# VectorE's sums and norms as single pieces over heads 1 to 13, four norms put off, and accumulating transfers for beta and the bias row

**Profile.** The page is one execution under the profiler, slowest core; times in us unless marked ns, Lnnn a source line. Parts: engine busy times, 40 slices in busy tenths (PEclk is TensorE's granted clock), DMA queues, the critical chain, the costliest instruction groups (busy, mean ns, idle before and its releaser), DMA issues.

```text
span 1081.4 us, 22515 instructions; the slowest of 8 cores (1074.6 to 1081.4 us)
## 1 busy us (share of the span) xinstructions
PE 1021.1 (94%) x9060; PEld 514.6 (48%) x9060; DVE 651.7 (60%) x829; ACT 519.0 (48%) x625; POOL 99.6 (9%) x137
## 2 busy tenths in 40 slices
PE   0889998899999999999998999999999999999998
PEld 0355645445555465555554444444444444444443
DVE  4645677656666667656446458435653334847976
ACT  1037977889999999999997960000000000000000
POOL 1200112100011110000111121011010100000000
PEclk9899999999999999999999999999999999999999
DMA  8996945453242522413366546554032222010033
GB/s 240 215 188 214 176 119 157 128 108 83 87 108 80 119 68 63 113 36 64 61 124 106 100 92 108 165 78 78 1 42 38 36 43 77 2 65 15 1 156 155
DMA packets 83192, 105.63 MB, mean 98 GB/s; under 512 B 51953, under 2 KB 56049, under 8 KB 83090
## 3 DMA queue, kind: packets, MB, share of 16 engines
q0 software_dynamic: 22272, 42.03, 21.6%
q1 hardware_dynamic: 57698, 62.15, 20.2%
q10 hardware_dynamic: 3120, 0.01, 0.2%
HBM read 101.90 MB, written 16.78 MB: 110 GB/s over the span
## 4 chain that ended last, share of the span: by engine, by line
PE 82%; DMA 7%; DVE 3%; DVEq 3%; issue 2%; ACT 1%; POOL 1%; ACTq 0%; SPq 0%; POOLq 0%
PE P L730 39%; PE P L668 12%; PE P L649 10%; PE P L575 9%; DMA wq_sb<-wq 4%; PE P L607 4%; PE P L586 4%; DMA mod<-wmod 2%; PE P L618 2%; ACT PT L505 1%; DVEq L912 1%; DVEq L895 1%; DVE mod L796 1%; PE P L611 1%; PE P L543 0%
## 5 line engine op out<-in xcount | busy, mean ns | idle before, releaser
L505 ACT ACTIVATE PT<-P 128x1024 bf16<-128x1024 f32 x512 | 492.1, 1024 | 100.2 <-PE P L651 88.7
L1095 DVE SCALAR_TENSOR_TENSOR facc<-P,wgate,facc 128x1024 bf16<-128x1024 f32 x88 | 112.9, 1283 | 139.0 <-PE P L730 137.6
L668 PEld LDWEIGHTS P<-Vt,PT 128*128 128x128 bf16 x4096 | 139.8, 98 | 118.2 <-issue 117.9
L668 PE MATMUL P<-Vt,PT 128*128 128x65 bf16 x4096 | 170.3, 194 | 9.2 <-DVE ct L896 8.6
L730 PE MATMUL P<-wv_sb,h2T 128*128 128x512 bf16 x512 | 112.1, 379 | 0.0
L730 PE MATMUL P<-wk_sb,h2T 128*128 128x512 bf16 x512 | 111.3, 379 | 0.0
L730 PE MATMUL P<-wo_sb,h2T 128*128 128x512 bf16 x512 | 110.8, 379 | 0.0
L730 PE MATMUL P<-wq_sb,h2T 128*128 128x512 bf16 x432 | 94.2, 379 | 0.0
L649 PE MATMUL P<-Qn,Kt 64*128 64x512 bf16 x256 | 82.4, 383 | 3.5 <-DVE Qx L867 1.9
L649 PE MATMUL P<-Qx,Kt 64*128 64x512 bf16 x256 | 82.2, 381 | 0.7 <-ACT PT L505 0.6
L651 PE MATMUL P<-Qx,Kt 64*128 64x512 bf16 x256 | 82.5, 383 | 0.0
(11 more groups left out here) (145 smaller groups left out, 918.8 us busy)
## 6 DMA issues: line engine op xcount, KB each, us to landing
mod<-wmod POOLq DMA_DIRECT2D x32, 512.0 KB, 4.8
xin<-x SPq DMA_DIRECT2D x16, 512.0 KB, 5.4
mod<-wmod SPq DMA_DIRECT2D x16, 512.0 KB, 9.9
xr<-x SPq DMA_DIRECT2D x16, 512.0 KB, 4.1
xnew<-xr SPq DMA_DIRECT2D x16, 512.0 KB, 2.6
wq_sb<-ew POOLq DMA_DIRECT2D x16, 256.0 KB, 6.1
wk_sb<-ew POOLq DMA_DIRECT2D x16, 256.0 KB, 5.9
wv_sb<-ew POOLq DMA_DIRECT2D x16, 256.0 KB, 6.7
```

The source lines that it names most:

```text
L505: q.activation(PT[n % 4][:, :], S[n % 3][:, :], AF.Exp, bias=-3.0, scale=0.125).then_inc(sem["exp_done"])
L668: mm = q.matmul(pv3[:, b, :], cols(PT[n % 4], 4 * i + b, 128), v4[:, h % 4, 2 * p + i, :], start=(p == 0 and i == 0 and b == 0), stop=(p = ...
L1095: q.scalar_tensor_tensor(acc, ps[:, :], w, acc, ALU.mult, ALU.add).then_inc(sem["job_free"])
```

**Old kernel.**

- time, median of 3 runs: 1085.68 us (1085.65 to 1086.0)
- profiled execution, slowest core: 1081.4 us (all cores: 1074.6 to 1081.4 us)
- TensorE busy: 1021.1 us, 94%
- VectorE busy: 651.7 us, 60%
- ScalarE busy: 519.0 us, 48%
- GpSimd busy: 99.6 us, 9%
- chain that ended last, TensorE's share: 82%

**Computes.**

```python
# x [8,2048,1024], c [8,1024], wmod [1024,6144]
sa, ca, ga, sb, cb, gb = split(silu(c) @ wmod)            # six rows per batch element
ga, gb = sign(g) * maximum(abs(g), 0.25)                  # each, sign(0) = +1
h = layernorm(x) * (1 + ca) + sa
Q, K, V = h @ wq + bq, h @ wk + bk, h @ wv + bv           # each reshaped to (B*16, 2048, 64)
ctx = softmax(Q @ K.T / 8) @ V                            # per (128-token) group
a = layernorm(ctx @ wo + bo + h) * gamma + beta
x = x + ga * a                                            # "xnew"
h = layernorm(x) * (1 + cb) + sb
g = softmax(h @ gate_w + gate_b); g = g * (g >= 0.1); g = g / sum(g)
x = x + gb * sum_e g[:, e] * (h @ expert_w[e] + expert_b[e])     # 8 experts
```

**Modification.** VectorE's pieces (`sum`, `stat`, `centre`, `scale`, `pre_*` for the norm after attention, `new_*` for the norm of xnew, the gate in four parts) are put in one order, and `side_steps` gives each the step at which it is run, from a table of costs and the steps at which units are due. The `new` norms of tiles 0 to 3 are done in heads 12 and 13 out of xnew, read back from DRAM into `xin`; `h2` gets a second buffer. The reductions M of rows 3, 4 and 5 stand in heads 4, 6 and 10. The product of `sel` with `borow`, which added the bias row to each output projection, stays for tile 0 alone; a unit R makes the broadcast row once, `bob`, and a GpSimd transfer with accumulation adds it into `hb` of each later tile. Beta times the gate is added to `xr` in the same way, and no longer by a GpSimd instruction; `BETGA` is float32 now. Transfers of rows, beta and bias go out in the order of `POOLED`.

```diff
             if h == 2:
-                u += [("M", 3, 0), ("M", 3, 1)]
+                u = [("R", 0, 0), ("R", 0, 1)] + u
+            if h == 4:
+                u = [("M", 3, 0), ("M", 3, 1)] + u
+            if h == 6:
+                u = [("M", 4, 0), ("M", 4, 1)] + u
+            if h == 10:
+                u += [("M", 5, 0), ("M", 5, 1)]
...
-        u += [("G", 0, 0), ("M", 5, 0), ("M", 5, 1), ("O", 13, 0), ("O", 13, 1)]
+        u += [("G", 0, 0), ("O", 13, 0), ("O", 13, 1)]
...
-SUMS = ([(0, s) for s in (13, 15, 17, 27, 29, 31)] + [(1, s) for s in (4, 6, 26, 28, 30)]
-        + [(2, s) for s in (2, 7, 9, 11, 13, 18, 20, 22, 26, 28)] + [(3, s) for s in (7, 9, 13)]
-        + [(4, 17), (4, 24)] + [(h, 24) for h in range(5, 11)])
...
+DEFERRED = 4
+TURNS = list(range(DEFERRED, 10)) + [0, 10, 1, 2, 11, 3] + list(range(12, NT))
+
+
+def side_lists():
+
+    side = {h: [] for h in range(NT)}
+    side[1] = [("stat", 4), ("stat", 5), ("centre", 4), ("scale", 4), ("clamp", 0), ("spread", 0),
+               ("centre", 5), ("scale", 5), ("clamp", 1), ("spread", 1), ("sum", 24), ("sum", 25)]
+    side[2] = [("pre_stat", 0), ("sum", 26), ("pre_centre", 0), ("pre_scale", 0), ("sum", 27),
+               ("sum", 28), ("stat", 6), ("stat", 7), ("sum", 29)]
+    side[3] = [("pre_stat", 1), ("sum", 30), ("pre_centre", 1), ("pre_scale", 1), ("centre", 6),
+               ("scale", 6), ("centre", 7), ("scale", 7), ("sum", 31), ("sum", 32)]
+    for h in range(4, NT):
+        t = h - 2
+        g = h // 2 + 2
+        work = [("pre_stat", t), ("pre_centre", t), ("pre_scale", t)]
+        if h == 14:
+            work = [("pre_stat", t), ("gate_max", 0), ("pre_centre", t), ("pre_scale", t),
+                    ("gate_sum", 0), ("gate_keep", 0), ("gate_part", 0)]
+        more = {4: (33, 34, 35, 36), 5: (37, 38, 39), 6: (40, 41), 7: (42, 43), 8: (44, 45), 9: (46, 47)}
+        if h in (12, 13):
+            a = 2 * (h - 12)
+            work = [("new_stat", a), ("pre_stat", t), ("new_centre", a), ("new_scale", a),
+                    ("pre_centre", t), ("pre_scale", t), ("new_stat", t), ("new_stat", a + 1),
+                    ("new_centre", t), ("new_scale", t), ("new_centre", a + 1), ("new_scale", a + 1)]
+        if g <= LAST and h % 2 == 1:
+            work += [(w, i) for i in (2 * g, 2 * g + 1) for w in ("centre", "scale")]
+        if t >= DEFERRED and h not in (12, 13):
+            work += [("new_stat", t), ("new_centre", t), ("new_scale", t)]
+        work += [("sum", k) for k in more.get(h, ())]
+        if g <= LAST and h % 2 == 0:
+            work += [("stat", 2 * g), ("stat", 2 * g + 1)]
+        side[h] = work
+    return side
+
+
+SIDE = side_lists()
...
+COST = {"stat": 1.6, "pre_stat": 1.6, "new_stat": 1.6, "clamp": 2.2, "spread": 1.5,
+        "gate_max": 0.8, "gate_sum": 1.2, "gate_keep": 1.3, "gate_part": 1.3}
+EVICT = {"Q": 0.8, "K": 0.8, "C": 0.8, "T": 0.8, "M": 0.8, "R": 0.8, "B": 0.8, "V": 0.8, "O": 0.8,
+         "E": 0.9, "G": 0.5}
+
+
+LAG = {"centre": ("stat", 6), "pre_scale": ("pre_stat", 6), "new_scale": ("new_stat", 6),
+       "gate_sum": ("gate_max", 4)}
...
+SLACK = 0.3
...
+def side_steps():
+
+
+    due = [0.0] * (NSTEP + 1)
+    for k in range(len(FIRST), len(ORDER)):
+        u = ORDER[k]
+        if u not in VALUES:
+            due[2 * ENDS[k] + 2] += 2.2 if u[:2] == ("M", 5) else EVICT[u[0]] + (1.0 if u[0] == "Q" and u[2] % 2 == 1 else 0.0)
+    for n in range(8, NSTEP, 8):
+        due[n] += 0.8
+    at, free = dict(HEAD0), 0.0
+    left = [(h, p) for h in range(NT) for p in SIDE[h]]
+    for n in range(NSTEP):
+        free = max(free, CLOCK[n]) + due[n]
+        nxt = next((m for m in range(n + 1, NSTEP) if due[m] > 0.0), NSTEP)
+        while left:
+            h, p = left[0]
+            soon = STEPS * h + (2 if p[0] == "pre_stat" else 0)
+            soon = max(soon, AFTER.get(p, 0))
+            if p[0] in LAG:
+                what, lag = LAG[p[0]]
+                soon = max(soon, at[what, p[1] | 1 if what == "stat" else p[1]] + lag)
+            if p[0] in ("clamp", "spread"):
+                soon = max(soon, 2 * ENDS[UNIT["M", 2, 1]] + 3)
+            if p[0] == "gate_max":
+                soon = max(soon, 2 * ENDS[UNIT["G", 0, 0]] + 3)
+            cost = COST.get(p[0], 1.35)
+            if n < soon or free + cost > CLOCK[nxt] + SLACK:
+                break
+            at[p] = n
+            free += cost
+            left.pop(0)
+    assert not left, left
...
+AT = side_steps()
+
+
+POOLED = sorted([(max(AT["sum", k - 3], AT["spread", 1] if k > 24 else 0) + 1, "row", k)
+                 for k in range(19, 48)]
+                + [(AT["spread", 1] + 2, "beta", 0), (AT["spread", 1] + 2, "beta", 1)]
+                + [(STEPS * (t + 1) + 2, "beta", t) for t in range(2, 12)]
+                + [(2 * ENDS[UNIT["R", 0, 1]] + 4, "bias", 1)] + [(STEPS * (t + 1) + 1, "bias", t) for t in range(2, 13)])
...
     def h2_trip(q, t):
-        q.wait_ge(sem["h2_done"], t + 1)
-        q.dma_start_transpose(h2T4[:, t, :, :], h2[:, :]).then_inc(sem["h2T_in"], 16)
+        k = TURNS.index(t)
+        q.wait_ge(sem["h2_done"], k + 1)
+        if t == 8:
+            q.wait_ge(sem["acc_step"], 48)
+        q.dma_start_transpose(h2T4[:, t, :, :], H2[k % 2][:, :]).then_inc(sem["h2T_in%d" % (k % 2)], 16)
+
+    def x_again(q, t):
+
+        if t < NT:
+            q.wait_ge(sem["xn_out%d" % (t % 2)], 16 * (t // 2))
+            q.dma_start(xr[t % 2][:, :], x_h.ap()[128 * t:128 * (t + 1), :]
+                        ).then_inc(sem["xr_in%d" % (t % 2)], 16)
+
+    def new_again(q, t):
+
+        if t < 2:
+            q.wait_ge(sem["hb_done"], NT - 1 + t)
+        else:
+            q.wait_ge(sem["h2_done"], TURNS.index(t - 2) + 1)
         q.wait_ge(sem["xn_out%d" % (t % 2)], 16 * (t // 2 + 1))
-        if t + 2 < NT:
-            q.dma_start(xr[t % 2][:, :], x_h.ap()[128 * (t + 2):128 * (t + 3), :]
-                        ).then_inc(sem["xr_in%d" % (t % 2)], 16)
+        q.dma_start(xin[t % 2][:, :], xn_h.ap()[128 * t:128 * (t + 1), :]
+                    ).then_inc(sem["x_in%d" % (t % 2)], 16)
...
     def x_and_beta(q, t):
-        if t < NT - 1:
-            q.wait_ge(sem["exp_done"], STEPS * (t + 1) + 28)
+        if t == 0:
+            q.wait_ge(sem["gamga_done"], 1)
         q.wait_ge(sem["xr_in%d" % (t % 2)], 16 * (t // 2 + 1))
-        q.tensor_tensor(xr[t % 2][:, :], xr[t % 2][:, :], BETGA[:, :], ALU.add
-                        ).then_inc(sem["xrb_done"])
+        q.dma_start(xr[t % 2][:, :], BETGA[:, :], accum_op=ALU.add
+                    ).then_inc(sem["xrb_in%d" % (t % 2)], 16)
+
+    def bias_row(q, t):
+
+        if t == 1:
+            q.wait_ge(sem["unit_free"], UNIT[("R", 0, 1)] + 1)
+            q.wait_ge(sem["unit_free"], UNIT[("T", 0, 1)] + 1)
+        if t in (2, 3):
+            q.wait_ge(sem["unit_free"], UNIT[("T", 1, 1)] + 1)
+        if t >= 4:
+            q.wait_ge(sem["hT_in"], 32 * (t // 2 - 1))
+        if t >= 2:
+            q.wait_ge(sem["exp_done"], STEPS * (t + 1))
+        q.dma_start(hb[t % 6][:, :], bob[:, :], accum_op=ALU.add
+                    ).then_inc(sem["hbo_in%d" % (t % 2)], 16)
...
+        for _, what, k in POOLED:
+            if what == "row":
+                if k == 24:
+                    load_w(q, 3, wo_h)
+                    q.dma_start(bvcol[:, :], bv_h.ap().rearrange("a (f p) -> p (f a)", p=128),
+                                allow_slow_non_contiguous=True).then_inc(sem["bv_in"], 16)
+                if k == 32:
+                    q.dma_start(gw_bf[:, :].rearrange("p (f g) -> p f g", f=NFC),
+                                gw_h.ap().rearrange("(f p) g -> p f g", p=128)
+                                ).then_inc(sem["gw_in"], 16)
+                q.wait_ge(sem["acc_step"], k - 2)
+                load_row(q, k)
+            if what == "beta":
+                x_and_beta(q, k)
+            if what == "bias":
+                bias_row(q, k)
+        for h in range(13, NT):
+            q.wait_ge(sem["unit_done"], UNIT[("QKV"[h - 13], LAST, 3)] + 1)
+            for fc in range(NFC):
+                q.wait_ge(sem["exp_done"], STEPS * h + 3 * fc + 1)
+                load_expert(q, h - 13, fc)
+            x_and_beta(q, h - 1)
+            bias_row(q, h)
+        x_and_beta(q, NT - 1)
...
             for fc in range(NFC):
-                q.matmul(out, cols(ctx[g % 2], fc, 128),
-                         W[3][:, DM * fc + 512 * j:DM * fc + 512 * (j + 1)],
-                         start=(fc == 0), stop=False)
+                mm = q.matmul(out, cols(ctx[g % 2], fc, 128),
+                              W[3][:, DM * fc + 512 * j:DM * fc + 512 * (j + 1)],
+                              start=(fc == 0), stop=(fc == NFC - 1 and g > 0))
+                if fc == NFC - 1 and g > 0:
+                    mm.then_inc(sem["unit_done"])
                 yield
```

(172 more changed lines are left out.)

139 lines of the change are left out of this document (63 added, 76 removed).

**After the run.** The kernel now needs 1.5% more time.

The changed kernel takes 1106.33 us (median of 18 runs) against 1086.18 us for the kernel before (18 runs); some executions of either kernel fell in a slower state, most with one die at a lower clock, and the ratio over the others is 1.0147, with a 95% interval of 1.0121 to 1.0174. The profiled execution has a span of 1098.3 us on the slowest core, and the cores lie far apart: 1076.3 to 1098.3 us, where they lay at 1074.6 to 1081.4 us before.

A forecast was written before the change was run, and what follows sets the result against it. TensorE was taken to set the pace, with ScalarE close behind and VectorE keeping it waiting in early heads and head 14. The sum was 1085.7 - 5 (bias row) - 0.4 - 9.5 (idle time), about 1071 us, range 1062 to 1081 us.

The forecast's parts named there:

- VectorE's pieces in a new order: Early heads and head 14: single pieces between evictions and divisions cut TensorE's waits, part of the 9.5 us expected back.
- the four norms put off: Heads 12 and 13: they cost VectorE about 17 us, where it has idle time, so not on the path.
- the additions of beta: GpSimd: these additions leave the engine and are not on the path; no gain counted.
- The way to the other side: GpSimd's queue: accumulating transfers ahead of weight rows land late, 1 us a head over 15 heads, about 1095 us; slower 0.08.
- The idle time in the early heads and in head 14: TensorE idles 14.7 us in four rows, kept waiting by VectorE; some two thirds, 9.5 us, expected back.
- the granted clock would dip less: The four rows with idle time: granted clock, 0.95 in two of them, should dip less; no separate size.
- the four stretches: Windows 145:180, 180:216, 216:252 and 570:606, where TensorE idled 3.8, 3.6, 2.6 and 4.7 us before.
- The bias row: Attention and expert stages: products leave TensorE, 0.215 us each, sum 6.0 us; ScalarE may keep 1 us, so 5 subtracted.
- the expert stage's 0.4 us: Expert stage: a separate 0.4 us subtracted in the sum, where 2 bias products go.
- the 28 products: Bias products saved on TensorE: of 30 in attention 2 stay and 2 are made once; 2 more go in the expert stage.
- the 1.5 us in 35: Settled head of 35 us: TensorE always busy, ScalarE 33.50 us, so ScalarE only some 1.5 us behind.

The follow-up runs named there:

- the fastest version: Changed kernel with hT transposes ahead of h2 in SyncE's order and accumulating transfers of heads 3 to 12 moved 12 to 13 steps later: 1074.76 us.
- a run slowed by 1.2%: Kernel before, with the last norm of heads 7, 9 and 11 run at steps 21 and 23 in place of 13: 1100.1 us, ratio 1.0124.

**Why the prediction was wrong.**

The forecast was 1071 us, a gain of 15 us; the kernel became slower, by a ratio of 1.0147 (1.0121 to 1.0174), or from 1086.18 to 1106.33 us by the medians of all runs.

**Main cause.** The change makes VectorE finish the last norm (h2) of heads 7, 9 and 11 some 29 to 30 us into a head of 32 to 33 us, where it was 18.5 us before. SyncE issues transfers in program order, and the transposes into hT, which the projections of the next head read, stand behind the transpose of h2 and a 512 KB reload. In head 7 they went out at 31.3 us in place of 27.0, and the second landed at 40.0 in place of 31.1 us, 7.6 us into the next head; TensorE waited three times for about 4 us, with a granted clock of 0.52, 0.59 and 0.66 in the 7 us behind each wait. Heads 8, 10 and 12 took 121.1 us in place of 98.4. With the transposes moved ahead of h2 and the reload in SyncE's program, in these and the other odd heads, and nothing else altered, they took 102.7 us and the kernel 1086.79 us, 1.0007 times the time before.

Two things are in that landing: the late place in the queue and the slow landing beside other transfers. In the kernel before, with the transposes alone held back to 31 us of the head, nothing was lost where they landed within 2.1 us of the next head; where a row of wmod beside them put the landing at 6.2 to 6.7 us, the next head took 3.8 to 4.4 us more, and the whole kernel 1087.74 us (ratio 1.0015). In the changed kernel, with the transposes left late and the accumulating transfers moved to the middle of the head, heads 8, 10 and 12 took 113.0 us in place of 121.1. So the order holds 18.4 of the 22.7 us, and most of the rest is the reduction in head 10 (below); some 8 of the same us come back as well when the landing is made quicker.

**Step that failed: VectorE's pieces in a new order were counted as a gain alone, and a later h2 at nothing.** The forecast had VectorE's work cut into pieces and set between other work, for a gain of 9.5 us, and of the four norms put off and the additions of beta it said that neither is on the path. It asked which engine's busy time the change adds to, and found VectorE's idle time enough for it. It did not ask what else waits, in program order, behind the result of a norm that moves, and the norms that did the harm are not the four put off, but those that stayed in heads 7, 9 and 11. VectorE's busy time hardly changed (651.7 and 652.3 us); the moment at which h2 comes did, by about 10 us.

**The way to the other side was half right.** It named accumulating transfers ahead of the weight rows in GpSimd's queue, at 1 us in each head, and so some 1095 us. That occurred in one place, head 4: GpSimd stood 20 us before a transfer of beta, and VectorE waited 5.0 and 5.6 us for a row of wmod on cores 4 and 6 of the changed kernel, where the head took 39.4 and 40.1 us (36.6 in the median). Moving the transposes ahead, which also delays a reload in head 3 that beta waits for, made the wait 8.7 us on one core and the head 41.6 us in the median; with the accumulating transfers 12 to 13 steps later as well it took 35.5 us. The larger loss was in SyncE's queue, which the forecast did not name. Moving the accumulating transfers alone, with SyncE's order kept, left the kernel at 1098.66 us, and 8.5 us of that is a delay in head 14 which this edit itself brought.

**The idle time in the early heads and in head 14: right in mechanism, its size confounded.** Forecast 9.5 us; heads 2, 3 and 14 shrank by 14.7 us together. But each of the three also lost one reduction of a modulation row, 2.2 us of TensorE's time, which went to heads 4, 6 and 10. Without these 6.6 us some 8 us are left for the idle time. Read from the stretches themselves, TensorE's idle time fell from 14.7 to 7.8 us, with a new stop of 5.7 us among the 7.8. That the granted clock would dip less did not come true: in the four stretches it was 0.95, 1.00, 0.95 and 1.00 before and 0.90, 1.00, 1.00 and 0.95 after, and three full stretches fell to 0.90.

**The bias row: mis-sized.** Forecast about 5 us in the attention stage; this also counted the expert stage's 0.4 us twice, once among the 28 products and once by itself. Heads 5, 7, 9 and 15, whose TensorE work is otherwise the same, shrank by 1.2, 0.1, 0.4 and 0.5 us; heads 11 and 13 grew by 0.6 us each. In the fastest version (1074.76 us) the eight such heads, 5, 7, 8, 9, 11, 12, 13 and 15, are together as long as before, to 0.1 us. In head 7 ScalarE was busy for 31.2 of 32.5 us before and 31.6 after, so that there was less room above it than the 1.5 us in 35 that the forecast read. What holds these heads at their length no run settled. The expert stage gave 0.6 us (forecast 0.4).

**Left out: the reductions of the modulation rows 4 and 5 move into full heads.** Head 6 took 34.8 us against 32.8, and head 10 took 36.1 against 32.8 even with the transposes early. The trace shows what they cost (core 2 of the changed kernel; start, us, what, and in brackets the idle time before it and what ended it):

```profile
305.14 1.10 PE L727 MATMUL P<-mod,ones 128*128 128x512 f32 x2
307.35 1.10 PE L727 MATMUL P<-mod,ones 128*128 128x512 f32 x2
472.72 1.10 PE L727 MATMUL P<-mod,ones 128*128 128x512 f32 x2
475.69 1.10 PE L727 MATMUL P<-mod,ones 128*128 128x512 f32 x2 [0.74 <-DVE u L990]
478.66 1.02 PE L791 MATMUL P<-wo_sb,ctx 128*128 128x512 bf16 x4 [0.73 <-DVE u L990]
```

In head 6 the four float32 products take 2.2 us of a TensorE that was full. In head 10 they take as long again, and TensorE waits twice more, 0.7 us each, until VectorE has emptied the bank.

**What the sum was worth.** With both queue faults mended and all else of the change kept, the kernel takes 1074.76 us (0.9895 of before), 3.8 us above the forecast. That it comes so near is in part luck, since errors cancel: heads 2, 3 and 14 gave 14.0 us there where 9.5 were forecast, the bias row gave next to nothing in the full heads where about 5 were, and heads 6 and 10 cost 5.4 us that were not in the sum. The order of the queues turned 11 us of gain into a loss of 16 us by the ratio, 20 us by the medians.

**What to carry to other kernels.**

When a piece of work is moved on one engine, follow its result into every queue that waits for it in program order, and list what stands behind that wait; a transfer that is needed soon should not stand behind one whose input comes late. Compare the landing of a transfer with the moment of its first use, not its issue: a landing within 2.1 us of the next head's start cost nothing, one at 6.2 to 6.7 us cost a head 3.8 to 4.4 us, and one at 7.6 us cost 6.5 us. An experiment's edit brings losses of its own, as in heads 4 and 14 here; look for them before its time is read. Judge an experiment by the stretches that the theory names: a run slowed by 1.2%, as forecast, turned out to be slow for the most part in other heads and for another reason.

**What had not been expected of the hardware.**

- In head 2 of the changed kernel, cores 2, 4 and 6 stopped for 5.7, 3.5 and 2.4 us ahead of the second product of the broadcast bias row, with nothing in the profile that released them ("issue"); the granted clock was 0.74, 0.63 and 0.57 in the 7 us after it. The same stop of 4.3 to 5.4 us is there in three of eight cores of the fastest version (1074.76 us), and it was on none before. With the transposes moved ahead there was such a stop in head 8 too, 6.4 us on one core. In core 2 the trace has packets of the two instruction queues at 167.3 and 167.7 us, inside the stop (164.5 to 170.2 us). That the stop is a late load of instructions fits this and was not tried.
- An accumulating transfer of 512 KB within the chip took 7.7 us in the median to land and one of 256 KB 4.0 us, where the plain reload of 512 KB took 4.5 us. Other transfers were under way beside each, so these are not the times of one alone. From the list of transfers of the changed kernel, core 2:

```profile
xr<-x SPq DMA_DIRECT2D x16, 512.0 KB, 4.5
xr<-BETGA POOLq DMA_DIRECT2D x16, 512.0 KB, 7.7
hb<-bob POOLq DMA_DIRECT2D x15, 256.0 KB, 4.0
```
